# ScalarE spreads bq, and normalises tile 2 ahead of the split of the first transposed pair

### What does this kernel compute?

```python
# x: (8, 1024, 256) f32; weights (256, 256)
xn = (x - mean(x)) / sqrt(var(x) + 1e-5)                 # over the last axis
q, k, v = xn @ wq.T + bq, xn @ wk.T + bk, xn @ wv.T + bv
attn = softmax(q @ k.T * 256 ** -0.5) @ v
W2 = ffn_W + up_aux @ (lora_up @ (lora_down @ down_aux))
out = x + attn + xn @ W2.T + ffn_b
```

### What was edited?

ScalarE, ahead of its first normalised tile, waits for `small` and writes the two halves of `bq_wide`; VectorE no longer does, and starts with the statistics of tile 0. On ScalarE `make_xn(2)` now stands ahead of `turned_hi(0)` and not behind it.

```diff
@@ block.scalar
+            act.wait_ge(small_loaded, DMA)
+            for o in range(DT):
+                nc.scalar.activation(bq_wide[:, o, :], bq_col[:, o:o + 1].to_broadcast([PT, PT]), ACT.Copy)\
+                  .then_inc(bq_spread, 1)
             make_xn(0)
             act.wait_ge(wv_loaded, DMA)
             nc.scalar.activation(vf_hi[:, :, 0:D], wv_t_sb, ACT.Copy).then_inc(wv_hi_made, 1)
+            make_xn(2)
             turned_hi(0)
-            make_xn(2)
             turned_hi(1)
@@ block.vector
-            dve.wait_ge(small_loaded, DMA)
-            for o in range(DT):
-                nc.vector.tensor_copy(bq_wide[:, o, :], bq_col[:, o:o + 1].to_broadcast([PT, PT]))\
-                  .then_inc(bq_spread, 1)
-
```

### What did one profiled run look like?

The page is one execution under the profiler, slowest core; times in us unless marked ns, Lnnn a source line. Parts: engine busy times, 40 slices in busy tenths (PEclk is TensorE's granted clock), DMA queues, the critical chain, the costliest instruction groups (busy, mean ns, idle before and its releaser), DMA issues.

```text
span 508.9 us, 8249 instructions
## 1 busy us (share of the span) xinstructions
PE 503.8 (99%) x3016; PEld 449.6 (88%) x3016; DVE 363.7 (71%) x825; ACT 277.3 (54%) x588; POOL 377.8 (74%) x228
## 2 busy tenths in 40 slices
PE   8999999999999999999999999999999999999997
PEld 7789988989889898998989889898998989899897
DVE  5779976958489585876768766696748748376594
ACT  3668873474736738266482657537474553724450
POOL 4768939886699966997869969799678976671730
PEclk9999999999999999999999999999999999999999
DMA  8120023000220005010050100501011010100102
GB/s 230 53 83 3 1 71 137 1 41 2 96 112 1 41 1 196 12 43 0 1 207 2 42 1 1 206 2 42 0 51 75 1 43 0 42 0 2 42 3 81
DMA packets 7681, 25.08 MB, mean 49 GB/s; under 512 B 836, under 2 KB 2778, under 8 KB 6746
## 3 DMA queue, kind: packets, MB, share of 16 engines
q1 hardware_dynamic: 7498, 24.54, 13.4%
q10 hardware_dynamic: 144, 0.03, 0.0%
HBM read 16.17 MB, written 8.39 MB: 48 GB/s over the span
## 4 chain that ended last, share of the span: by engine, by line
PE 97%; DMA 1%; DVE 0%; ACT 0%; POOL 0%; issue 0%; POOLq 0%
PE o_ps L1212 12%; PE o_ps L1211 12%; PE o_ps L1210 11%; PE g_ps L1082 10%; PE g_ps L1083 10%; PE g_ps L1084 10%; PE s_ps L1082 9%; PE s_ps L1083 9%; PE s_ps L1084 9%; DMA small<-in_small 1%; PE o_ps L1083 1%; PE o_ps L1084 1%; PE o_ps L1082 1%; PE g_ps L1154 0%; PE s_ps L1212 0%; PE s_ps L1211 0%
## 5 line engine op out<-in xcount | busy, mean ns | idle before, releaser
L532 POOL TENSOR_TENSOR p_lo<-s,p_hi 128x1024 fp32r<-128x1024 f32 x60 | 143.8, 2429 | 39.7 <-ACT p_hi L702 39.6
L695 ACT ACTIVATE s<-s,e 128x512 f32<-128x512 f32 x128 | 84.3, 713 | 117.4 <-DVE s L929 117.4
L1212 PE MATMUL o_ps<-v_lo,p_hi 128*128 128x256 f32 x480 | 136.1, 283 | 0.0
L1211 PE MATMUL o_ps<-v_hi,p_lo 128*128 128x258 f32 x480 | 135.1, 282 | 0.0
L1210 PE MATMUL o_ps<-v_hi,p_hi 128*128 128x258 f32 x480 | 134.6, 281 | 0.0
L1210 PEld LDWEIGHTS o_ps<-v_hi,p_hi 128*128 128x128 f32 x480 | 91.3, 190 | 1.7
L1211 PEld LDWEIGHTS o_ps<-v_hi,p_lo 128*128 128x128 f32 x480 | 91.1, 190 | 1.6
L1212 PEld LDWEIGHTS o_ps<-v_lo,p_hi 128*128 128x128 f32 x480 | 90.2, 188 | 0.0
L888 DVE SCALAR_TENSOR_TENSOR tile_max<-s_ps,e,tile_max 128x512 f32<-128x512 f32 x80 | 59.9, 749 | 34.2 <-PE s_ps L1084 32.6
L1082 PE MATMUL s_ps<-xt_hi,zt_hi 128*128 128x512 f32 x192 | 74.9, 390 | 0.0
L1083 PE MATMUL s_ps<-xt_lo,zt_hi 128*128 128x512 f32 x192 | 74.7, 389 | 0.0
(11 more groups left out here) (167 smaller groups left out, 1001.0 us busy)
## 6 DMA issues: line engine op xcount, KB each, us to landing
out<-base SPq DMA_DIRECT2D x15, 512.0 KB, 2.7
x_sb<-in_L_attn_x SPq DMA_DIRECT2D x7, 1024.0 KB, 8.1
x_t<-in_x_t SPq DMA_DIRECT2D x6, 1024.0 KB, 6.1
x_sb<-in_L_attn_x SPq DMA_DIRECT2D x4, 256.0 KB, 5.7
out<-base SPq DMA_DIRECT2D x4, 128.0 KB, 1.9
s<-in_L_attn_wk SPq DMA_DIRECT2D x1, 256.0 KB, 4.6
s<-in_L_attn_wq SPq DMA_DIRECT2D x1, 256.0 KB, 5.2
s<-in_L_attn_wv SPq DMA_DIRECT2D x1, 256.0 KB, 5.5
```

Source lines behind the costliest of these rows:

```text
L532: nc.gpsimd.tensor_tensor(p_pair(g, p_lo_sb, j), s_pair(j), p_pair(g, p_hi_sb, j).bitcast(f32), ALU.subtract).then_inc(p_lo_made, 1)
L695: nc.scalar.activation(s[:, n, :], s[:, n, :], ACT.Exp, bias=e[b % 2][:, n:n + 1]).then_inc(p_made, 1)
L1211: nc.tensor.matmul(o[:, 0:D + ONES], lo, v_hi[i][:, n, 0:D + ONES], start=False, stop=False)
L1212: mm = nc.tensor.matmul(o[:, 0:D], hi, v_lo[i][:, n, :], start=False, stop=last)
```

### How long did it take before?

| what | value |
|---|---|
| time, median of 3 runs (lowest to highest) | 510.98 us (510.89 to 511.2) |
| the profiled execution: its time | 510.75 us |
| the profiled execution: span of the core | 508.9 us |
| TensorE matmuls (PE) busy | 503.8 us, 99% |
| VectorE (DVE) busy | 363.7 us, 71% |
| ScalarE (ACT) busy | 277.3 us, 54% |
| GpSimd (POOL) busy | 377.8 us, 74% |
| the chain that ended last: PE | 97% |
| the chain that ended last: the load of `small` (bq and bk among it) | 1% |

### What happened to the run time?

New time over old: 0.9986, so close to no change.

The changed kernel takes 510.28 us (median of 22 runs, 509.95 to 510.94) against 511.01 us for the kernel before in the same runs (22 runs, 510.7 to 511.47): 0.73 us less, ratio 0.9986 with a 95% interval of 0.998 to 0.9993. So it is faster, clear of noise, by 0.14%; by the interval the gain is 0.36 to 1.02 us. The profiled execution took 510.32 us. The one of before took 510.75 us, 0.26 us under the median of its kernel: one trace against one trace shows only 0.4 us of the 0.73.

The account below looks back on a forecast made before the run. TensorE was taken to bound the kernel, with only its start in the first 12 us able to move the end. 510.98 - 0.31 + 0 to 0.05 gave about 510.7 us, range 510.35 to 511.1.

Parts of the forecast that it names:

- it would stay within 0.2%: Whole kernel: the gain of 0.06% lies under the bound of 0.2%; chance of ending within 0.2% 0.89, faster by more 0.07.
- TensorE bounds the kernel, and only its start can move: Whole kernel: TensorE's matmuls are busy 503.8 of 508.9 us; only starting its stream earlier in the first 12 us moves the end.
- The swap, forecast at 0.31 us: Second pair's transposes: making ScalarE's tile 2 ahead of the first split, ready by 9.8, removes TensorE's wait of 0.31 us.
- the late split of the first pair would still fit: ScalarE's first split: low part ends near 11.1, while the product needing it would now want to start near 11.2.
- The spread, forecast at 0 to 0.05 us: VectorE's statistics start 0.36 us earlier, but first transposes follow matmuls that waited for wq, so TensorE gains almost nothing.
- bq's spread by ScalarE costs nothing: ScalarE's two copies take about 0.55 us, bq is spread near 5.6, and 0.21 us of slack stands behind its matmuls.
- hardly move: TensorE's matmuls that read bq, at 5.85 us before, would start at nearly the same time.
- The slower side: Late bq spread delays first matmuls past the slack, late split holds the first product: about 511.4 us; over 0.2% slower, chance 0.04.

### Why was the prediction right or wrong?

The measured time, 510.28 us, lies under the stated range of 510.35 to 511.1 us. The direction, and that it would stay within 0.2%, were forecast; the size was not. The forecast was 0.3 us, and the medians moved by 0.73.

**The main cause.** Each half of the change takes a wait from in front of TensorE in the first 12 us, and each is worth about 0.45 us: the second pair's transposes no longer wait for a tile that ScalarE makes behind the first pair's split, and the first pair's no longer wait for statistics that VectorE takes behind bq's load and copies. With the swap of tile 2 and the first split alone the kernel took 510.63 us against 511.07, with bq's spread moved to ScalarE alone 510.62 us, and with both 510.19 us: 0.44 and 0.45 us alone, 0.88 together (0.73 in the first comparison, of 22 runs).

**"TensorE bounds the kernel, and only its start can move": right.** In eleven traces, of eight different kernels, TensorE's first matmuls on `a` start between 14.62 and 16.35 us, and the span is always 493.68 to 493.78 us longer than that start (before: 508.9 - 15.21 = 493.69; after: 508.5 - 14.76 = 493.74). What the start-up wins or loses is passed to the end one for one, and nothing else moved.

**The swap, forecast at 0.31 us: mechanism right, term mis-sized; it measured 0.44 us.** The 0.31 us were the idle time that the trace lists before the second pair's transposes, counted from the modelled end of the matmuls ahead, 9.03 + 1.03 = 10.06. But TensorE starts its next instruction ahead of that end when the operand is there: the changed kernel starts the same transposes at 9.92, behind matmuls that started at 9.06 and end by the trace at 10.09. With the swap alone they started 0.87 us behind the start of those matmuls with no wait for the tile; in the kernel before that would have been 9.90, and they started at 10.36, so the wait was 0.46 us. The transposes came 1.83 us behind those of the first pair before and 1.36 after; with the swap alone it was 1.34. The gain is not quite free of ScalarE: in a second trace of the changed kernel wv's load landed late, the tile behind it too, and the distance was 1.40. The Trainium skill, TensorE: Matmul & The Clock Gate, section "Step-by-step: what each phase is for", says that one matmul drains while the next is already filling the array; the trace agrees, with 0.17 us between the start of the next and the listed end of the last. That the late split of the first pair would still fit was right: its low part ended at 10.38 + 0.69 = 11.07, and the product that needs it started at 11.13. It fits only just: that product starts 0.71 to 0.72 us behind the matmuls ahead of it in the two traces of the changed kernel and 0.67 to 0.68 us in the nine others, so the late split costs some 0.04 us.

**The spread, forecast at 0 to 0.05 us: this step failed; it measured 0.45 us.** The argument was that the first transposes follow the matmuls on wq, which wait for wq's load, so that earlier statistics win nothing. It took one trace for the kernel, and again a modelled end for the time at which TensorE is free (7.42 + 1.05 = 8.47; in traces in which the transposes do follow those matmuls they start 0.89 to 0.91 us behind the matmuls' start, which here is 8.31 to 8.33, and they started at 8.53, 0.05 us behind the end of the tile, 7.88 + 0.60 = 8.48). The runs show in its place:
- With the spread on VectorE, ScalarE's first tile starts 2.84 to 2.86 us behind bq's landing, in five traces. With the statistics first it starts 2.57 to 2.58 us behind tile 0's own landing, in five others, and in those that show both landings bq's is 0.19 us the later. That makes the tile 0.27 + 0.19 = 0.46 us earlier. It isn't all gained: with the spread on VectorE and the tile last, the first transposes start 3.50 to 3.51 us behind bq's landing (four traces); with it on ScalarE they start 3.04, 3.20, 3.27 and 3.30 us behind it. That is 0.20 to 0.46 us, as TensorE's queue came last in three of these four.
- The time of that landing differs from run to run: tile 0 between 4.70 and 5.33 us where it is seen, bq between 4.89 and 6.16. The trace of before that the forecast rested on had bq by 5.03, and took 510.75 us, 0.26 under the median. A later trace of the same kernel that took about the median, 511.04 us, had bq at 5.34, and there the tile ended at 8.78 us and the transposes started at 8.84; in one with bq at 6.16 TensorE sat idle for 0.48 us for it.
- Putting VectorE's two copies in twice moved the median by +0.29 us (511.33 against 511.04, the interval of the ratio includes 1), and taking four of the 24 warming transposes from TensorE's queue moved nothing (511.02 against 511.04; in its trace the first transposes waited 0.37 us for the tile). Both say that at the median the statistics count and not TensorE's queue, within what such intervals can say.

**"bq's spread by ScalarE costs nothing": right in effect, for a reason that has to be said.** ScalarE's two copies took 0.51 us, near the 0.55 estimated. The matmuls that read bq did not "hardly move", as was said: in the trace after TensorE waited 0.26 us for the copies and started them at 6.16 in place of 5.85. But its matmuls on wq started at 7.46, where they had started at 7.42. When VectorE kept the spread but did it behind the first statistics, the tile was as early (2.58 us behind the landing), bq reached TensorE's matmuls only at 6.53, the transposes followed the matmuls on wq at 8.75, and the kernel took 510.96 us, no measurable gain. There early statistics did not pay, because bq was late.

**The slower side** (a late bq and a late split that hold up the products, 511.4 us) did not come: the wait for bq was there, 0.26 us, but the matmuls on wq, which had waited 0.21 us for wq's load before, started only 0.04 us later, and the late split held up the first product by some 0.04 us.

**What stays open.** How the 0.45 us of the spread come about in full. The earlier tile explains 0.20 to 0.46 us in the four traces that show it, 0.30 on average; whether the rest is chance of the landings, or TensorE's queue, is not shown. In six of the eleven traces the first transposes followed that queue, which was free later than the tile: three have the spread on ScalarE, one has bq late, but two have VectorE's spread ahead of the statistics (the swap alone, with the transposes at 8.89 and the tile made by 8.49, and the kernel with VectorE's copies doubled). With the spread on ScalarE, 20 warming transposes in place of 24 gave 510.55 us against 510.62, which does not settle it, as TensorE then waited 0.36 us for wk's load. The first transposes start at the later of two that lie within some tenths of a microsecond, and how often each is the later one was not settled. The intervals of the single halves are as wide as the halves (0.9983 to 1.0001 for the spread, 0.9982 to 0.9999 for the order); that the two add up to the whole, that of the 11 runs of either half only one (510.99 and 510.89) lies above the fastest of the 33 of the kernel before (510.82), and the offsets in the traces, carry the split.

### What carries over to other kernels?

When the main engine never waits after its start-up, look for the whole gain there, and price each wait from starts of instructions (how soon the next starts behind the same one elsewhere in the trace), not from listed idle time or modelled ends. Where two chains meet within some tenths of a microsecond behind a load, one trace shows one draw of the landing times: compare its own time with the median, and take the sum for an early and for a late landing. Work that needs only its own tile should not queue behind a small load, and the work that needs the small load should still get it soon, from an engine that is idle then.

### What did the runs show of the hardware that had not been expected?

The 24 warming transposes, the same in the six kernels that have all of them, lasted 4.35 us in one trace and up to 5.38 us in others, though the granted-clock column (1.00) is the same in both. They start 0.21 us apart at first and 0.11 us apart later on, about the ratio of TensorE's two levels, 1.2 and 2.4 GHz. When the engine went from one level to the other is inferred here from that pace, which the column does not show. Windows on the tile `identity` on TensorE, in the kernel before (window, its length in us, busy time and in brackets the instructions that touch the window, granted clock, DMA share, GB/s):

```profile
4.50:5.00 0.50, 0.50 (x6) 1.00 1.04 374
5.00:5.50 0.50, 0.50 (x7) 1.00 0.94 311
```

and in the kernel with the swap of tile 2 and the first split alone:

```profile
4.50:5.00 0.50, 0.50 (x5) 1.00 1.07 390
5.00:5.50 0.50, 0.50 (x4) 1.00 1.02 383
5.50:6.00 0.50, 0.50 (x4) 1.00 0.99 350
6.00:6.50 0.50, 0.50 (x5) 1.00 1.07 363
```

Seven transposes touch the half microsecond from 5.00 in the first and four in the second: by the pace the engine had sped up before 5 us in one and only after 6 us in the other, having done the same work since 1.52 us in both. The Trainium skill, TensorE: Matmul & The Clock Gate, section "What's actually happening", says that the number of slow matmuls at the start of the same kernel differs from run to run; the traces agree, with 4.35, 4.89 and 5.27 us for the 24 transposes in three traces of the kernel before.

The loads of the start land at times that differ by over a microsecond between runs of one kernel (bq at 5.03, 5.34 and 6.16 us in three traces of the kernel before), and the whole kernel moves with them: 510.75, 511.04 and 511.89 us.
